# Router scores of two token tiles in two column groups of TensorE, copied and stored tile by tile

## The diff under test

The two token tiles of a router job become two matmuls of 128 columns instead of one of 256. Both load the same eight columns of `wg`, one into column group 0 and one into column group 32 of TensorE (`tile_position`), and write to PSUM partitions 0 to 7 and 32 to 39. `rscore` becomes two pieces at partitions 64 and 96. VectorE makes one copy for each tile, and each tile is stored by its own DMA, with the counts of the semaphores doubled.

```diff
--- before.py
+++ after.py
@@ -92,8 +92,9 @@
         bo_row = sb("bo_row", [P, D])
         ident = sb("ident", [P, P])
         mx = sb("mx", [P, QT, HG])
-        rows3 = sb("rows3", [64 + E, QW], F32R)
-        mx_hi, mx_lo, rscore = rows3[0:HG, :], rows3[32:32 + HG, :], rows3[64:64 + E, :]
+        rows3 = sb("rows3", [96 + E, QW], F32R)
+        mx_hi, mx_lo = rows3[0:HG, :], rows3[32:32 + HG, :]
+        rscore = [rows3[64 + 32 * i:64 + 32 * i + E, 0:P] for i in range(2)]
         wg = sb("wg", [P, CT, E])
         ones = sb("ones", [P, DK])
         b_q, b_k, b_v = (sb(f"b_{n}", [P, NG]) for n in "qkv")
@@ -228,7 +229,7 @@
                 "v": lambda: (v_done, of_values(b, t)),
                 "o": lambda: (x2_done, KT * (b - 1) + t + 1),
                 "rt": lambda: (xnT_done, KT * (b - 1) + t + 1),
-                "rs": lambda: (rscore_done, RS * (b - 1) + t + 1),
+                "rs": lambda: (rscore_done, 2 * (RS * (b - 1) + t + 1)),
                 "lt": lambda: (xT_lo_done, KT * (b + 1) + t + 1),
             }[kind]()
 
@@ -319,8 +320,10 @@
                 sp.dma_start(xn_dram[bass.ds(b, 1)].rearrange("o (t p) d -> p (o t) d", p=P), tok2[:, :, :]).then_inc(xn2_out, 16)
 
             def store_router(b, t):
-                sp.wait_ge(rscore_done, RS * b + t + 1)
-                sp.dma_start(router_dram[bass.ds(b, 1), :, t * QW:(t + 1) * QW].rearrange("o e p -> e (o p)"), rscore.bitcast(F32)).then_inc(rscore_out, 16)
+                for i in range(2):
+                    sp.wait_ge(rscore_done, 2 * (RS * b + t) + i + 1)
+                    s = slice(t * QW + i * P, t * QW + (i + 1) * P)
+                    sp.dma_start(router_dram[bass.ds(b, 1), :, s].rearrange("o e p -> e (o p)"), rscore[i].bitcast(F32)).then_inc(rscore_out, 16)
 
             load_x(0)
             load_ctx(0, 0)
@@ -394,7 +397,7 @@
                         store_xn(b - 1)
                         store_router(b - 1, 0)
                     if u == 7 and not first:
-                        sp.wait_ge(rscore_out, 16 * RS * b)
+                        sp.wait_ge(rscore_out, 32 * RS * b)
                         sp.sem_inc(rscore_seen, 1)
 
             over_batches(sp, B, body)
@@ -408,7 +411,7 @@
             sp.wait_ge(x2_out[0], 32 * B)
             sp.wait_ge(x2_out[1], 32 * B)
             sp.wait_ge(xn2_out, 16 * B)
-            sp.wait_ge(rscore_out, 16 * RS * B)
+            sp.wait_ge(rscore_out, 32 * RS * B)
 
         @block.tensor
         def _(pe):
@@ -447,9 +450,11 @@
                 if kind == "rs":
 
                     pe.wait_ge(xnT_done, KT * (b - 1) + 2 * t + 2)
+
                     for c in range(CT):
-                        last = nc.tensor.matmul(bank[0:E, 0:2 * P].rearrange("e (t p) -> e t p", t=2), wg[:, c, :],
-                                                ctx_f[:, :, c * P:(c + 1) * P], start=(c == 0), stop=(c == CT - 1))
+                        for i in range(2):
+                            last = nc.tensor.matmul(bank[32 * i:32 * i + E, 0:P], wg[:, c, :], ctx_f[:, i, c * P:(c + 1) * P],
+                                                    start=(c == 0), stop=(c == CT - 1), tile_position=(0, 32 * i))
                 else:
                     if kind == "lt":
                         src = tok
@@ -819,8 +824,9 @@
                 elif kind == "rs":
                     dve.wait_ge(job_done, done)
                     if t > 0:
-                        dve.wait_ge(rscore_out, 16 * (RS * (b - 1) + t))
-                    nc.vector.tensor_copy(rscore.bitcast(F32), bank[0:E, 0:2 * P]).then_inc(rscore_done, 1)
+                        dve.wait_ge(rscore_out, 32 * (RS * (b - 1) + t))
+                    for i in range(2):
+                        nc.vector.tensor_copy(rscore[i].bitcast(F32), bank[32 * i:32 * i + E, 0:P]).then_inc(rscore_done, 1)
                 elif kind == "lt":
                     dve.wait_ge(xT_hi_done, KT * (b + 1) + t + 1)
                     s = slice(t * P, (t + 1) * P)
```

## The program it belongs to

```python
x = x + _L0_xattn_ref(_layernorm(x), ctx_1024, ctx_1024, mask, wq, bq, wk, bk, wv, bv, wo, bo)
x = x + _L0_ffn_ref(_layernorm(x), Wg, W1, W2, W3)

def _L0_ffn_ref(x, Wg, W1, W2, W3):
    ...
    x_flat = x.reshape(n, c)                       # n = 8192 tokens, c = 512
    scores = (x_flat @ Wg.T).T                     # 8 experts x 8192
    top_vals, token_idx = jax.lax.top_k(scores, capacity)   # capacity = 1024
    token_w = jax.nn.softmax(top_vals, axis=-1)
    xg = x_flat[token_idx]
    h = silu(einsum('eic,ehc->eih', xg, W1)) * einsum('eic,ehc->eih', xg, W3)
    y = einsum('eih,ech->eic', h, W2) * token_w[..., None]
    out = zeros_like(x_flat).at[token_idx.reshape(-1)].add(y.reshape(-1, c))
```

## The kernel as it stood

| | before |
|---|---|
| time, median of three runs | 3062.48 us |
| the profiled execution: time / span | 3062.96 us / 3061.1 us |
| TensorE (PE) busy, of the span | 2833.1 us, 93% |
| VectorE (DVE) busy | 1822.0 us, 60% |
| ScalarE (ACT) busy | 1300.4 us, 42% |
| GpSimd (POOL) busy | 1525.2 us, 50% |
| TensorE's granted clock, mean | 0.968 of full speed |

### One profiled run, no edit

One profiled execution on the slowest core, in us unless ns is written; L12 is line 12 of the kernel. 1 busy time (PEld: TensorE's weight loads), 2 busy tenths in 40 slices (PEclk: granted clock), 3 DMA queues, 4 the chain that ended last, 5 costly groups with the idle time before them and its releaser, 6 DMA issues. The chain is left out here.

```text
span 3061.1 us, 46953 instructions
## 1 busy us (share of the span) xinstructions
PE 2833.1 (93%) x17729; PEld 2175.1 (71%) x17729; DVE 1822.0 (60%) x2758; ACT 1300.4 (42%) x2200; POOL 1525.2 (50%) x994
## 2 busy tenths in 40 slices
PE   5999999999999999999999951599999999999998
PEld 4677777777777777777777630488888888788887
DVE  4776776777677677777767738535343443535331
ACT  3555565665565556556555520122222232322221
POOL 2787787787777778777877742111111211111111
PEclk8999999999999999999999975699999999999999
DMA  5455545545555454654545321113233332323321
GB/s 172 118 154 146 170 135 160 150 128 156 160 147 145 143 160 136 170 160 122 155 147 170 105 77 55 55 38 100 64 80 87 71 86 53 110 43 94 74 45 19
DMA packets 147301, 348.97 MB, mean 114 GB/s; under 512 B 16240, under 2 KB 17520, under 8 KB 140976
## 3 DMA queue, kind: packets, MB, share of 16 engines
q1 hardware_dynamic: 130736, 311.93, 34.5%
q0 software_dynamic: 14336, 33.56, 6.1%
q10 hardware_dynamic: 2048, 1.05, 0.1%
HBM read 227.33 MB, written 117.70 MB: 113 GB/s over the span
## 5 line engine op out<-in xcount | busy, mean ns | idle before, releaser
L659 ACT ACTIVATE probs<-ps_exp 128x512 f32<-128x512 f32 x1024 | 611.3, 599 | 468.6 <-PE ps_exp L490 457.8
L843 DVE TENSOR_REDUCE mx<-ps_max 128x1 f32<-128x512 f32 x1024 | 670.7, 685 | 181.6 <-PE ps_max L480 177.3
L990 POOL TENSOR_TENSOR psumk<-psumk,probs 128x1024 f32<-128x1024 f32 x256 | 612.2, 2391 | 27.8 <-ACT probs L659 1.7
L1674 POOL DMA_INDIRECT out<-y,idx_out x64 | 102.8, 1606 | 919.3 <-DVE y L1570 683.7
L990 POOL TENSOR_TENSOR psumk<-probs 128x1024 f32<-128x1024 f32 x128 | 304.4, 2378 | 365.4 <-PE ps_av L518 339.1
L490 PEld LDWEIGHTS ps_exp<-qs,ks 100*128 100x128 f32 x2048 | 367.9, 190 | 153.7 <-DMA qs<-rows 50.7
L490 PE MATMUL ps_exp<-qs,ks 100*128 100x256 f32 x2048 | 435.7, 295 | 32.5 <-DMA qs<-rows 30.4
L480 PE MATMUL ps_max<-ks,qs 98*128 98x512 f32 x1024 | 399.7, 411 | 15.5 <-DVE mx L843 11.2
L1428 PE MATMUL ps_h<-exT_hi,ew_hi 128*128 128x512 f32 x1024 | 401.8, 392 | 1.5 <-DVE exT_lo L1546 1.5
L1428 PE MATMUL ps_h<-exT_lo,ew_hi 128*128 128x512 f32 x1024 | 399.2, 390 | 0.0
L1428 PE MATMUL ps_h<-exT_hi,ew_lo 128*128 128x512 f32 x1024 | 398.8, 389 | 0.0
(11 more groups left out here) (203 smaller groups left out, 4971.5 us busy)
## 6 DMA issues: line engine op xcount, KB each, us to landing
qs<-q_parts SPq DMA_DIRECT2D x192, 256.0 KB, 4.4
ks<-k_parts SPq DMA_DIRECT2D x192, 256.0 KB, 6.6
w_stage<-in_weights SPq DMA_DIRECT2D x48, 1024.0 KB, 4.9
tok<-in_x SPq DMA_DIRECT2D x32, 1024.0 KB, 6.8
k_parts<-k_st SPq DMA_DIRECT2D x64, 512.0 KB, 2.9
q_parts<-q_st SPq DMA_DIRECT2D x64, 512.0 KB, 6.5
ctx_f<-in_ctx SPq DMA_DIRECT2D x64, 256.0 KB, 7.4
out<-tok SPq DMA_DIRECT2D x64, 256.0 KB, 4.5
```

Of the source, the lines that this page charges most:

```text
L659: nc.scalar.activation(probs[:, kt, h, :], ps_exp[:, h, :], ACT.Exp, scale=SCALE).then_inc(exp_done, 1)
L843: nc.vector.tensor_reduce(out=mx[:, qt, pair:pair + 1], in_=ps_max[:, qt, :], axis=AX_X, op=ALU.max).then_inc(max_done, 1)
L990: nc.gpsimd.tensor_tensor(out=psumk[:, :, :], in0=probs[:, 0] if step == 0 else psumk[:, :, :], in1=probs[:, step + 1], op=ALU.add).then_i ...
L1674: pool.indirect_dma_start(out=out, out_offset=bass.IndirectOffsetOnAxis(ap=idx_out[:, i:i + 1], axis=0), in_=y[:, i % HTT, :], in_offset=N ...
```

## A guess before measuring

The prediction took TensorE to bound the attention stage. 29 us saved on router jobs, less 7 us given back (6 waiting for maxima, 1 for copy and store), made 22 us, to 3041 us, between 3030 and 3059.

## Timing with the edit

Faster: a run takes 0.95% less time than it did.

The changed kernel took 3035.11 us, the median of four runs (3031.92 to 3036.94), against 3062.09 us of the kernel before in four runs (3060.46 to 3066.61): 27.0 us less, a ratio of 0.9905 with a 95% interval from 0.9889 to 0.9921. The profiled execution took 3036.09 us.

The account below looks back on a forecast made before the run.

Parts of the forecast that it names:

- TensorE bounds attention: Attention stage, 300 to 1000 us: TensorE busy 682.2 of 700 us, so time off its queue comes off the span.
- The saving: Router jobs on TensorE: two column groups stream abreast, 0.91 us saved a job, 32 times 29 us.
- the give-back: Sum taken off the 29 us: 6 us of waiting for rows of maxima, 1 us for second copy and store.
- The size of the saving: Each router job on TensorE: 16 matmuls at 0.057 us, 0.91 us a job instead of 1.82.
- The term that was mis-sized most: Jobs just before a unit's last scores: next unit waits for its maxima, 0.4 us for 16 jobs, 6 us back.
- The last term: VectorE's doubled copy and the second store at the hand-over to the experts: 1 us back.
- The way to no gain: Router jobs: short matmuls don't pair, stay 1.82 us a job; second copy and store delay maxima; 3068 us, no separate chance.

## Review

### Why the prediction was right

The forecast was that TensorE bounds attention, that the two tiles of a router job would stream abreast in two column groups and save 29 us, and that 7 us of it would come back: 22 us less, 3041 us, with a range from 3030 to 3059 us. The kernel took 3035.11 us, 27.0 us less. The direction and the mechanism were right. The saving was put 2 us too high and the give-back nearly 7 us too high; the two errors partly cancel, so the total, 5 us off, looks better than the larger of them.

The main cause is the shorter block on TensorE. A router job took 1.82 us of TensorE's queue and takes 0.98 us with the two tiles in alternating column groups; 32 jobs x 0.84 us is 26.9 us, and 27.0 were measured. That they agree so closely is in part luck: the interval of the measured ratio allows 24 to 34 us, and one of the 32 jobs, the first of the last batch, ran at a granted clock of 0.50 (1.2 GHz), behind waits of TensorE of 4.87 and 1.14 us in the execution after, and went from 3.50 to 1.81 us. Two runs show that the block is the cause and that nothing else is needed. With the same instructions but all matmuls of the first group ahead of those of the second, the job took 1.41 us and the kernel saved only 14.0 us. With no column groups at all, one copy and one store, but half of the job's accumulation steps left out, the job took 0.95 us and the kernel saved 29.5 us.

That TensorE bounds attention held: it was busy 682.2 of 700 us in the middle of that stage before and 683.2 after, so a shorter block moved the end. From the start of one batch's job in unit 5 to the next is 108.1 us before and 106.5 us after (medians of the thirteen such stretches inside attention), 1.6 us less for two jobs.

The size of the saving, 0.91 us a job, took the whole job as halved: four column groups just ahead of it start a 256-column matmul every 0.054 us, and two groups of 128 columns were to start one every 0.057. Inside the job that came out: eight records started within 1.51 us before, eight pairs within 0.77 us after. What was not halved is the step from the last of them to the next block, 0.31 us before and 0.21 after. So it was 0.84 us instead of 0.91, 2 us less in all. The Trainium skill, in "TensorE: Matmul & The Clock Gate", Part 3 on packing small matmuls, gives 2.38 for three column tiles of 32 columns with 512 streamed, 0.79 of the full factor; this trace has 1.82 / 0.98 = 1.86 for two with 128 columns, 0.93 of it.

The term that was mis-sized most is the 6 us that the job ahead of the last scores of unit 5 was to give back to the wait for the rows of maxima. Nothing of it is seen. With the column groups in that job alone the kernel saved 16.4 us, no less than the 13.6 (16 x 0.85) that the shorter blocks are worth, and in the changed kernel the wait is 24.4 us where it was 26.0. The step that failed was to take the wait at the start of unit 7, 0.37 us behind a transpose job, for what unit 6 would meet behind a shortened router job; the forecast itself read no wait behind a router job. Ahead of unit 7 the DMA engines move 2.19 MB in 7 us and are full, and for 3.5 us behind their issue no packet of the rows moves. Ahead of unit 6 they move 0.02 MB in 6 us, and the last bytes of the rows have moved 2.9 us before they are needed even with the shorter job, so 0.84 us more or less in front of them changes nothing; in no batch of either trace does unit 6 wait for them. That the other traffic holds the rows up ahead of unit 7 is the likely reading, which no run here tested. Had the traffic of the two stretches been compared, the sum would have been the 29 us of the blocks less 1.

The last term, 1 us for the second copy and the second store, was small enough to be lost: at the hand-over to the experts they cost 0.12 us, and VectorE, busy 60% of the span, took 3.7 us of added work. The way to no gain, 16 short matmuls that don't pair, didn't happen.

### What to carry to other kernels

On an engine that is busy nearly all of a stage, the price of a block is the distance from its start to the next instruction's start, and a shorter block is worth count times difference, unless the next thing to come waits for something else. Whether it does is read at that very place: when did the awaited transfer land there, and how full were the DMA engines? A wait seen elsewhere, behind a block that looks alike, can belong to other traffic. And when narrow matmuls are put into column groups, alternate the groups from one instruction to the next: one group after the other kept only half of the gain here, 14.0 of 27.0 us.

### What the runs showed of the hardware

With all matmuls of one column group ahead of those of the other, the two still overlapped in part: 16 records took 1.41 us, where one after another at 0.114 us they would take 1.82, and the count in flight went from three to six and back to two. If each group by itself starts one about every 0.114 us (half of the 0.228 of 256 columns, an estimate), the second must have begun about 0.4 us before the first was through. Had all starts of the first group come before the second's, the two could have shared no more than one record's step, and the job would have taken about 1.7 us (1.82 less 0.114). So it seems that a matmul can start while earlier ones of another group still wait for theirs. The Trainium skill, in "TensorE: Matmul & The Clock Gate", Part 3 ("The mechanism"), says that matmuls start and end strictly in program order; these counts don't agree with that for two column groups, though the trace doesn't name the group of a record.
